# Graph layer with a normalised adjacency and a layer norm: far tiles' row sums on ScalarE, an earlier split, four columns kept in the first rows

## Chip, cores and metric

One core of one Trainium2 chip. The metric is the time of one execution on the device in microseconds, the median of the runs shown; lower is better.

## Reference, cut to what matters

```python
# x (8192, 128) f32, adj (8192, 8192) f32, sparse values but stored dense
deg = jnp.sum(adj, axis=1)
d = deg ** (-0.5)
d = jnp.where(jnp.isinf(d), 0.0, d)
out = (d[:, None] * adj * d[None, :]) @ (x @ weight) + bias
y = layernorm(x + out)          # over 128 channels, no scale or shift
```

## The kernel before, in words

The adjacency is cut into 16 by 16 tiles of 512 x 512, 1 MiB each. The host lays each out transposed, 8 KB in each of 128 partitions (`adj_t`), so one load is one stretch of memory. A product (row, column) multiplies such a tile by the scaled support of its column, d * (x @ weight), and adds into a PSUM bank of its row; there are 256 products. The support of column j is known only when row j of the adjacency is summed whole, as its degree is needed. So the work goes in 16 steps and a last one, and step i sums row i and makes the products that row i - 1 has released.

**Which tiles are loaded twice.** Row i's tiles from the diagonal on (columns i to 15) are summed before their columns' factors exist. Those up to `REACH[i]` columns beyond the diagonal (`waiting`, L45) stay in SBUF until their product. The others (`far`, L48) are summed, dropped and loaded again for their product in the last step. The tiles left of the diagonal are loaded once, for the product; that product's row sum comes as one more row of the same matmul, since the support's first column holds ones (L569). With the REACH of before there are 84 far tiles, so 340 loads of a tile.

**The order** is written out by a planner (`step`, L80). A step has: x @ weight of the row (L713), one lower product (`HEAD`), then six (`MID`) with the chain of the row before between them, then the rest. The chain is: `fold` (L413), degree matmuls (L724), copy of the degree (L439), power on GpSimd (L545), `guard` (L444, L447), `scale` (L580), and for split columns the factor's two parts (L586 on ScalarE, L454 on VectorE). Behind it come the products of column i - 1, with the tiles to be summed spread between the products. `LOOK[i]` says how many rows below row i the lower products of step i may reach: with a larger number more are made, and loaded, in the early steps. Every engine walks this one list in order and takes what is its own; SyncE issues the loads in the list's order.

**Two kinds of product.** A plain one is four fp32 matmuls of 512 columns (`multiply`, L745; the profile has two records for each). A split one first has ScalarE round the tile to fp32r (`round_tile`, tile_hi, L597), then VectorE take the rest (`rest_of_tile`, tile_lo, L462), then TensorE run twelve matmuls: tile_hi by both parts of the factor (L757, L758) and tile_lo by the high part (L762). Products are split from step `SPLIT_FROM` on, for columns from `PLAIN` on: before 180 are split and 76 plain. tile_lo is written over the tile itself.

**The row sums** of tiles from the diagonal on are VectorE adds of whole tiles, 128 x 2048 (`add_tile`, L411), then `fold` adds the four quarters (L421, L426), adds the bank's row of ones' sums (L431), and four groups of small matmuls by ones turn it into degrees.

**Buffers.** There are 24 of 8 KB a partition: 3 which later become tile_hi (`tile_by_hi`), 13 of their own (`OWN`, two of which become tile_hi in the last step), 8 which the factors take over two columns at a time (`tile_by_factors`). A load gets the buffer that comes free first; SyncE waits for what last used it (L374): a product, or an add. At the end, rows 13 to 15 and then the second turn of rows 0 to 12 are finished one by one (banks copied or added to what was parked in memory, turned back by L775, residual, squares, power, store); `row_of` (L54) gives their order.

Of the kernel before, what the change touches and what calls it, by code (L numbers as in the profile page):

```python
# [5 lines left out]
def normalized_adjacency_layernorm(nc, adj_t, x, x_t, weight, bias, parked, out):  # L6
# [14 lines left out]
    P = 128  # L21
# [9 lines left out]
    OWN = 13  # L31
    HI = 3
    HEAD, MID = 1, 6
    SPLIT_FROM = 8
    PLAIN = 2
    AHEAD, AHEAD_SECOND = 1, 2
    ROWS = 4
    MORE_HI = 2
    CHAIN_AT = [0, 1, 2, 3, 4, 5]
    LOOK = [0,1,2,2,2,2,2,2,2,2,2,2,2,2,1,0]  # L40
    REACH = [3,3,3,3,3,3,3,2,2,2,2,2,2,2,1,0]
# [8 lines left out]

    FIRST_DONE = min(i for i in range(NT) if not far(i))
    TURNS = NT + FIRST_DONE

    def row_of(turn):  # L54
        return turn if turn < NT else turn - NT if turn < NT + 2 else TURNS + 1 - turn
# [15 lines left out]
    def summed(i):  # L71
        return far(i)[::-1] + waiting(i)[::-1]
# [7 lines left out]
    def step(i):  # L80
# [11 lines left out]
        if i < NT:  # L92
            upper = [("sum", i, j) for j in summed(i)]
# [6 lines left out]
        chain += [("factor", i - 1, 0)] if i >= SPLIT_FROM and i > PLAIN else []  # L100
# [13 lines left out]
        if i == SPLIT_FROM - 1:  # L114
            for j in range(PLAIN, i):
                last = max(n for n, item in enumerate(items) if item[0] == "product" and item[2] == j)
                items.insert(min(last + 3, len(items)), ("factor", j, 0))
# [5 lines left out]
    split = [(t, j) for s in plan[SPLIT_FROM:] for what, t, j in s if what == "product" and j >= PLAIN]  # L123
# [5 lines left out]
    def with_fetches(items):  # L129

        got = []
        for what, t, j in items:
            if what == "product":
                n = product_no[t, j]
                ahead = 0 if n < first_ahead else AHEAD if n < first_second else AHEAD_SECOND
                for p in products[len(fetched):n + ahead + 1]:
# [13 lines left out]
                     for j in range(NT)}  # L150

# [38 lines left out]
    for n, (what, t, j) in enumerate(order):  # L190
        if what == "sum" and j in far(t):
            key, until, after = (t, j), n + 1, ("sum", added_by(t, j))
        elif what == "sum" or (what == "fetch" and (t >= NT or j < t)):
            key, until, after = (t, j), place["product", t, j], ("product", product_no[t, j] + 1)
        elif what == "xw":
            loads.append(("x", t, 0, None))
            continue
        else:
            continue
# [35 lines left out]
    with ExitStack() as ctx:  # L235
# [34 lines left out]
        zeros = sb("zeros", [P, KB])  # L270
        degree = sb("degree", [P, KB])
# [43 lines left out]
        added = sem("added")  # L315
        multiplied = sem("multiplied")
# [26 lines left out]
        rows_of = x.rearrange("(t p k) c -> t p k c", k=KB, p=P)  # L343
        out_rows = out.rearrange("(t p k) c -> t p k c", k=KB, p=P)
# [14 lines left out]
        def _(sp):  # L359
            sp.dma_start(w_in[:, :], weight[:, :]).then_inc(weight_loaded, 16)  # L360
            for key, t, j, after in loads:
                if key == "x":
                    if t >= 1:
                        sp.wait_ge(xw_product, t)
                    sp.dma_start(xt_in[:, :], x_t[t]).then_inc(xt_loaded, 16)
                    continue
                if after is not None:
                    what, count = after
                    if what == "product":
                        sp.wait_ge(multiplied, count)  # L370
                    else:
                        sp.wait_ge(added, count)
                slot = slot_of[key]
                sp.dma_start(tiles[slot][:, :].rearrange("p (k r) -> p k r", k=KB),  # L374
                             adj_t[row_of(t), j]).then_inc(tile_loaded[slot], 16)

        @block.vector
        def _(dve):
# [54 lines left out]

            def add_parts(i):

                dve.wait_ge(degree_product, i + 1)
                if i >= 1:
                    dve.wait_ge(powered, i)
                nc.vector.tensor_copy(degree[:, :], degree_ps).then_inc(degree_ready, 1)  # L439
# [117 lines left out]
        def _(act):  # L557
# [40 lines left out]

            def park(r):
# [9 lines left out]
            def work(what, t, j):  # L609
# [3 lines left out]
                elif what == "save":  # L613
                    save_xw(t)
                elif what == "scale":
# [208 lines left out]
```

## Time and profile before

| | |
|---|---|
| median of 3 runs | 955.18 us (954.85 to 956.12) |
| the profiled execution, its own time | 956.24 us |
| its span, first to last instruction | 954.4 us |
| granted TensorE clock, mean | 0.96 |
| TensorE busy | 825.5 us, 86% |
| VectorE busy | 772.3 us, 81% |
| ScalarE busy | 438.1 us, 46% |
| moved by DMA | 376.69 MB, 395 GB/s in the mean |

How to read it: the durations below come from the one profiled execution. A matmul's end is modelled, so the records of TensorE overlap, and its pace is read from one start to the next. In rows of instructions the columns are start, duration (both in us), engine, line, operation, output<-input, shapes and count, then in brackets the idle time before it and what ended it. SPq is SyncE's DMA queue.

### The profile page before, as it was taken

To read this page: it belongs to the slowest core of one execution; us is meant where nothing else is said; L and a number is where in the kernel's file an instruction comes from. 1 tells how busy PE (TensorE), PEld (TensorE's weight loads), DVE (VectorE), ACT (ScalarE), POOL (GpSimd) and SP (SyncE) were. 2 spreads that over 40 slices of the span, in tenths; PEclk is the share of its full clock that TensorE was granted. 3 is DMA by queue.
4 is the path that set the end of the run, shared out by engine and by line. 5 is a ranking of instruction groups with operands and counts; after the bars stand their busy time and mean duration, and the time that the engine had idled before them with its cause. 6 is when DMAs were issued, how large, how long until landed. Compare 5 with 4: busy or idle time off the path is not lost. (4 is left out here: it accounts for less than half of the span.)

```text
span 954.4 us, 8740 instructions
## 1 busy us (share of the span) xinstructions
PE 825.5 (86%) x3088; PEld 565.7 (59%) x3088; DVE 772.3 (81%) x623; ACT 438.1 (46%) x515; POOL 76.4 (8%) x38
## 2 busy tenths in 40 slices
PE   0035858797989999989899999999999999999995
PEld 0012323343434444758586878778888888888774
DVE  5987676665545356999989898989999999999995
ACT  0000000000000011737375656576769788888886
POOL 0000000000000000001010101010110112222222
PEclk9986979798989999999999999999999999999998
DMA  8999999999999999999999999999888999999971
GB/s 359 421 421 421 422 421 421 421 421 423 421 420 400 423 422 422 421 421 420 422 374 413 422 419 405 383 413 407 323 328 327 386 418 418 418 417 418 418 294 44
DMA packets 60090, 376.69 MB, mean 395 GB/s; under 512 B 6672, under 2 KB 7056, under 8 KB 16528
## 3 DMA queue, kind: packets, MB, share of 16 engines
q1 hardware_dynamic: 51408, 360.80, 91.9%
q10 hardware_dynamic: 8640, 15.34, 4.3%
q8 instruction: 25, 0.41, 0.2%
q14 instruction: 17, 0.14, 0.0%
HBM read 368.51 MB, written 7.60 MB: 394 GB/s over the span
## 5 line engine op out<-in xcount | busy, mean ns | idle before, releaser
L462 DVE TENSOR_TENSOR tile_lo<-tile,tile_hi 128x2048 fp32r<-128x2048 f32 x166 | 375.4, 2286 | 21.5 <-ACT tile_hi L597 21.0
L597 ACT ACTIVATE tile_hi<-tile 128x2048 fp32r<-128x2048 f32 x166 | 312.2, 1912 | 79.2 <-PE acc L758 43.9
L757 PE MATMUL acc<-tile_hi,factors 128*128 128x512 f32 x720 | 282.8, 393 | 0.0
L758 PE MATMUL acc<-tile_hi,factors 128*128 128x512 f32 x720 | 280.5, 390 | 0.0
L411 DVE TENSOR_TENSOR sums<-sums,tile 128x2048 f32<-128x2048 f32 x87 | 199.2, 2290 | 27.2 <-DMA tile<-adj_t 25.8
L762 PE MATMUL acc<-tile_lo,factors 128*128 128x512 f32 x664 | 179.0, 391 | 7.4 <-DVE tile_lo L462 7.3
L745 PE MATMUL acc<-tile,scaled 128*128 128x512 f32 x368 | 171.2, 618 | 15.2 <-DMA tile<-adj_t 15.2
L758 PEld LDWEIGHTS acc<-tile_hi,factors 128*128 128x128 f32 x720 | 135.3, 188 | 27.5
L757 PEld LDWEIGHTS acc<-tile_hi,factors 128*128 128x128 f32 x720 | 135.2, 188 | 27.6
L762 PEld LDWEIGHTS acc<-tile_lo,factors 128*128 128x128 f32 x664 | 123.8, 188 | 37.3 <-DVE tile_lo L462 11.8
L745 PEld LDWEIGHTS acc<-tile,scaled 128*128 128x128 f32 x368 | 71.2, 198 | 104.2 <-issue 83.6
L571 ACT ACTIVATE scaled<-turned 128x508 f32<-128x508 f32 x16 | 9.5, 593 | 248.8 <-PE turned L713 248.8
L745 PE MATMUL acc<-tile_by_factors,scaled 128*128 128x512 f32 x144 | 80.0, 714 | 31.0 <-DMA tile_by_factors<-adj_t 21.5
L545 POOL TENSOR_TENSOR d<-degree,minus_half 128x4 f32<-128x4 f32 x16 | 32.0, 2001 | 714.3 <-DVE degree L439 714.3
L745 PEld LDWEIGHTS acc<-tile_by_factors,scaled 128*128 128x128 f32 x144 | 32.4, 231 | 74.1 <-issue 48.8
L439 DVE COPY degree<-turned 128x4 f32<-128x4 f32 x16 | 2.5, 156 | 74.0 <-PE turned L724 74.0
L745 PE MATMUL acc<-tile_by_hi,scaled 128*128 128x512 f32 x96 | 45.9, 627 | 13.8 <-DMA tile_by_hi<-adj_t 13.8
L713 PE MATMUL turned<-w_in,xt_in 128*128 128x128 f32 x128 | 18.9, 295 | 44.4 <-DMA xt_in<-x_t 44.4
L553 POOL TENSOR_TENSOR rstd<-variance,minus_half 128x4 f32<-128x4 f32 x16 | 43.7, 2732 | 158.9 <-DVE variance L500 158.9
L580 ACT ACTIVATE scaled<-scaled,d 128x127 f32<-128x127 f32 x64 | 20.4, 389 | 69.3 <-DVE d L447 69.2
L713 PEld LDWEIGHTS turned<-w_in,xt_in 128*128 128x128 f32 x128 | 18.2, 208 | 48.9 <-DMA xt_in<-x_t 44.7
L745 PEld LDWEIGHTS acc<-tile_by_hi,scaled 128*128 128x128 f32 x96 | 19.0, 202 | 38.7 <-issue 22.7
(57 smaller groups left out, 410.2 us busy)
## 6 DMA issues: line engine op xcount, KB each, us to landing
tile<-adj_t SPq DMA_DIRECT2D x296, 1024.0 KB, 13.2
tile_by_factors<-adj_t SPq DMA_DIRECT2D x32, 1024.0 KB, 17.4
tile_by_hi<-adj_t SPq DMA_DIRECT2D x12, 1024.0 KB, 21.3
xt_in<-x_t SPq DMA_DIRECT2D x16, 256.0 KB, 15.3
xt_in<-parked ACTq DMA_DIRECT2D x13, 256.0 KB, 10.2
sums<-x ACTq DMA_DIRECT2D x8, 256.0 KB, 7.6
scaled<-x ACTq DMA_DIRECT2D x8, 256.0 KB, 7.7
out<-sums ACTq DMA_DIRECT2D x8, 256.0 KB, 7.9
```

Source lines behind the costliest of these rows:

```text
L411: nc.vector.tensor_tensor(sums[:, :], before, tile(i, j), ALU.add).then_inc(added, 1)
L462: nc.vector.tensor_tensor(tile_lo[slot_of[t, j]][:, :], tile(t, j), tile_hi[hi_of[n]][:, :].bitcast(f32), ALU.subtract).then_inc(lo_ready, 1)
L545: nc.gpsimd.tensor_tensor(d[:, i, :], degree[:, :], minus_half[:, :], ALU.pow).then_inc(powered, 1)
L553: nc.gpsimd.tensor_tensor(rstd[:, e % ROWS, :], variance[:, e % ROWS, :], minus_half[:, :], ALU.pow).then_inc(rstd_ready, 1)
L571: nc.scalar.activation(scaled[:, i, 0, :, 1:C], xw_ps[:, :, 1:C], ACT.Copy).then_inc(xw_saved, 1)
L580: nc.scalar.activation(scaled[:, i, 0, k, 1:C], scaled[:, i, 0, k, 1:C], ACT.Copy, scale=d[:, i, k:k + 1]).then_inc(scaled_ready, 1)
L597: nc.scalar.activation(tile_hi[hi_of[n]][:, :], tile(t, j), ACT.Copy).then_inc(hi_ready, 1)
L713: last = nc.tensor.matmul(xw_ps[:, k, :], xt_in[:, k * P:(k + 1) * P], w_in[:, :], start=True, stop=True)
L745: mm = nc.tensor.matmul(bank, scaled[:, j, 0, k, :], tile(t, j)[:, k * TILE:(k + 1) * TILE], start=(first and k == 0), stop=(last and k == ...
L757: nc.tensor.matmul(bank, lo, moving, start=(first and k == 0), stop=False, skip_group_check=again)
L758: mm = nc.tensor.matmul(bank, hi, moving, start=False, stop=False, skip_group_check=again)
L762: mm = nc.tensor.matmul(bank, factors[:, j, 1, k, :], tile_lo[slot][:, k * TILE:(k + 1) * TILE], start=False, stop=(last and k == KB - 1), ...
```

## The change

The row sums of far tiles of rows 6 to 11 go from VectorE to ScalarE. The host passes the adjacency in its own layout too. A far part is a stretch of up to 2048 columns of every fourth row: four parts (k = 0 to 3) per stretch, 128 partitions each, summed along the row by an activation with an accumulator straight into degrees (`far_sum`). Rows 6 and 7 have six far tiles, so four parts of 2048 and four of 1024 columns; row 8 five, four of 2048 and four of 512; row 9 four of 2048; row 10 four of 1536; row 11 four of 1024. The parts of a row are joined by small adds on VectorE, and the degree is the matmuls' result plus that sum.

Products are split from step 6 instead of 8, and column 1 is split too from step 9 on. The lookahead is one in steps 1 to 7, where it was two from step 2 on; rows 0 to 2 keep four columns beyond the diagonal instead of three. There are two more buffers (26), for which the scratch space of descriptors made in software is cut down. In the second turn three rows (0 to 2) come ahead of the reversed ones instead of two. The diff, cut to its core:

```diff
     BANKS = 7
-    OWN = 13
+    OWN = 15
     HI = 3
     HEAD, MID = 1, 6
-    SPLIT_FROM = 8
-    PLAIN = 2
+    SPLIT_FROM = 6
+    PLAIN = [2,2,2,2,2,2,2,2,2,1,1,1,1,1,1,1,1]
     AHEAD, AHEAD_SECOND = 1, 2
...
     MORE_HI = 2
+    LEAD = 3
     CHAIN_AT = [0, 1, 2, 3, 4, 5]
-    LOOK = [0,1,2,2,2,2,2,2,2,2,2,2,2,2,1,0]
-    REACH = [3,3,3,3,3,3,3,2,2,2,2,2,2,2,1,0]
+    LOOK = [0,1,1,1,1,1,1,1,2,2,2,2,2,2,1,0]
+    REACH = [4,4,4,3,3,3,3,2,2,2,2,2,2,2,1,0]
+    BY_ROWS = range(6,12)
...
         return [j for j in range(i, NT) if j - i > REACH[i]]
+    def by_rows(i):
+        return i in BY_ROWS and len(far(i)) > 0
+    def far_parts(i):
+        return [(k, a, min(CELLS, N - a)) for a in range(far(i)[0] * TILE, N, CELLS) for k in range(KB)]
     FIRST_DONE = min(i for i in range(NT) if not far(i))
...
     def row_of(turn):
-        return turn if turn < NT else turn - NT if turn < NT + 2 else TURNS + 1 - turn
+        return turn if turn < NT else turn - NT if turn < NT + LEAD else TURNS + LEAD - 1 - turn
     def waited_for(j):
...
     def summed(i):
-        return far(i)[::-1] + waiting(i)[::-1]
+        return ([] if by_rows(i) else far(i)[::-1]) + waiting(i)[::-1]
     def lower_step(row, col):
...
         if i < NT:
-            upper = [("sum", i, j) for j in summed(i)]
+            upper = [("far", i, n) for n in range(len(far_parts(i)) if by_rows(i) else 0)]
+            upper += [("sum", i, j) for j in summed(i)]
         items = [("xw", i, 0)] if i < NT else []
...
                  ("scale", i - 1, 0)]
-        chain += [("factor", i - 1, 0)] if i >= SPLIT_FROM and i > PLAIN else []
+        chain += [("factor", i - 1, 0)] if i >= SPLIT_FROM and i > PLAIN[i] else []
         between = []
...
         items += between + body[:at] + parks + body[at:]
-        if i == SPLIT_FROM - 1:
-            for j in range(PLAIN, i):
-                last = max(n for n, item in enumerate(items) if item[0] == "product" and item[2] == j)
+        if SPLIT_FROM - 1 <= i < NT:
+            for j in range(PLAIN[i + 1], i if i < SPLIT_FROM else min(i, PLAIN[i])):
+                uses = [n for n, item in enumerate(items) if item[0] == "product" and item[2] == j]
+                last = max(uses) if uses else len(items) // 2
                 items.insert(min(last + 3, len(items)), ("factor", j, 0))
...
     product_no = {p: n for n, p in enumerate(products)}
-    split = [(t, j) for s in plan[SPLIT_FROM:] for what, t, j in s if what == "product" and j >= PLAIN]
+    split = [(t, j) for i in range(SPLIT_FROM, NT + 1) for what, t, j in plan[i]
+             if what == "product" and j >= PLAIN[i]]
     split_no = {p: n for n, p in enumerate(split)}
...
                      for j in range(NT)}
+    far_no = {(i, c): n for n, (i, c) in enumerate([(i, c) for what, i, c in order if what == "far"])}
     adds_before, n = [], 0
...
     for n, (what, t, j) in enumerate(order):
-        if what == "sum" and j in far(t):
+        if what == "far":
+            key, until, after = ("far", t, j), n, ("far", far_no[t, j] + 1)
+        elif what == "sum" and j in far(t):
             key, until, after = (t, j), n + 1, ("sum", added_by(t, j))
...
                         sp.wait_ge(multiplied, count)
+                    elif what == "sum":
+                        sp.wait_ge(added, count)
                     else:
-                        sp.wait_ge(added, count)
+                        sp.wait_ge(far_summed, count)
                 slot = slot_of[key]
-                sp.dma_start(tiles[slot][:, :].rearrange("p (k r) -> p k r", k=KB),
-                             adj_t[row_of(t), j]).then_inc(tile_loaded[slot], 16)
+                if key[0] == "far":
+                    k, a, width = far_parts(t)[j]
+                    sp.dma_start(tiles[slot][:, 0:width], adj_rows[t, :, k, a:a + width]
+                                 ).then_inc(tile_loaded[slot], 16)
+                else:
+                    sp.dma_start(tiles[slot][:, :].rearrange("p (k r) -> p k r", k=KB),
+                                 adj_t[row_of(t), j]).then_inc(tile_loaded[slot], 16)
         @block.vector
...
                                             ).then_inc(added, 1)
+            joined_before = [sum(len(far_parts(r)) // KB - 1 for r in range(i) if by_rows(r)) for i in range(NT)]
             def add_parts(i):
+                if by_rows(i):
+                    parts = len(far_parts(i))
+                    dve.wait_ge(far_summed, far_no[i, parts - 1] + 1)
+                    for c in range(1, parts // KB):
+                        nc.vector.tensor_tensor(far_sum[:, 0, :], far_sum[:, 0, :], far_sum[:, c, :], ALU.add
+                                                ).then_inc(far_joined, 1)
+                        dve.wait_ge(far_joined, joined_before[i] + c)
                 dve.wait_ge(degree_product, i + 1)
...
                     dve.wait_ge(powered, i)
-                nc.vector.tensor_copy(degree[:, :], degree_ps).then_inc(degree_ready, 1)
+                if by_rows(i):
+                    nc.vector.tensor_tensor(degree[:, :], degree_ps, far_sum[:, 0, :], ALU.add
+                                            ).then_inc(degree_ready, 1)
+                else:
+                    nc.vector.tensor_copy(degree[:, :], degree_ps).then_inc(degree_ready, 1)
             def guard(i):
...
                 nc.scalar.activation(tile_hi[hi_of[n]][:, :], tile(t, j), ACT.Copy).then_inc(hi_ready, 1)
+            def sum_far(i, c):
+                wait_loaded(act, ("far", i, c))
+                if c == 0 and far_no[i, c]:
+                    act.wait_ge(degree_ready, i)
+                k, a, width = far_parts(i)[c]
+                row = tiles[slot_of["far", i, c]][:, 0:width]
+                nc.scalar.activation(row, row, ACT.Copy, accum_out=far_sum[:, c // KB, k:k + 1]).then_inc(far_summed, 1)
             def park(r):
...
     nt, kb = n // tile, tile // part
-    adj = np.asarray(adj)
+    adj = np.ascontiguousarray(adj)
     x = np.ascontiguousarray(x)
...
     arrays = {
-        "adj_t": adj_t, "x": x, "x_t": x_t,
+        "adj_t": adj_t, "adj": adj, "x": x, "x_t": x_t,
         "weight": np.ascontiguousarray(L0_gnn_weight), "bias": np.ascontiguousarray(L0_gnn_bias),
     }
-    nc = bacc.Bacc("TRN2", target_bir_lowering=False, num_devices=1)
+    nc = bacc.Bacc("TRN2", target_bir_lowering=False, num_devices=1, dynamic_dma_scratch_size=256)
     aps = {name: nc.dram_tensor(name, a.shape, mybir.dt.from_np(a.dtype), kind="ExternalInput").ap()
...
     out = nc.dram_tensor("out", (n, c), mybir.dt.float32, kind="ExternalOutput").ap()
-    normalized_adjacency_layernorm(nc, aps["adj_t"], aps["x"], aps["x_t"], aps["weight"], aps["bias"],
+    normalized_adjacency_layernorm(nc, aps["adj_t"], aps["adj"], aps["x"], aps["x_t"], aps["weight"], aps["bias"],
                                    parked, out)
```

## Rows read from the trace of the kernel before

**Rows 1.** Windows: stretch, busy us (records) of five engines, granted clock, DMA share, GB/s

```profile
24.00:480.00 456.00, 362.21 (x1028) 192.07 (x1029) 322.85 (x192) 80.39 (x106) 12.54 (x10) 0.93 1.01 420
480.00:744.00 264.00, 262.12 (x1154) 209.39 (x1153) 243.23 (x144) 179.69 (x138) 16.72 (x7) 1.00 0.95 383
744.00:912.00 168.00, 167.59 (x762) 137.88 (x761) 160.70 (x224) 144.36 (x205) 36.47 (x15) 1.00 1.02 414
...
72.00:96.00 24.00, 13.81 (x26) 6.26 (x27) 16.68 (x10) 0.42 (x1) 0.00 (x0) 0.63 1.01 420
696.00:720.00 24.00, 24.00 (x116) 20.11 (x115) 22.05 (x15) 17.59 (x17) 2.99 (x1) 1.00 0.81 313
```

**Rows 2.** Waits of SyncE's DMA queue: us in total, times, longest

```profile
SPq L374 <- PE acc L762: 378.0, 146, 6.0
...
SPq L374 <- DVE sums L411: 96.3, 44, 6.1
```

**Rows 3.** Timeline of TensorE, L713: starts of steps 1, 8 to 10, 13 to 15

```profile
46.47 1.86 PE L713 MATMUL turned<-w_in,xt_in 128*128 128x128 f32 x7 [38.40 <-DMA xt_in<-x_t]
...
372.07 1.05 PE L713 MATMUL turned<-w_in,xt_in 128*128 128x128 f32 x8
...
419.67 0.49 PE L713 MATMUL turned<-w_in,xt_in 128*128 128x128 f32 x3
...
469.52 1.06 PE L713 MATMUL turned<-w_in,xt_in 128*128 128x128 f32 x8
...
518.48 1.05 PE L713 MATMUL turned<-w_in,xt_in 128*128 128x128 f32 x8
...
615.29 1.05 PE L713 MATMUL turned<-w_in,xt_in 128*128 128x128 f32 x8
...
667.52 1.05 PE L713 MATMUL turned<-w_in,xt_in 128*128 128x128 f32 x8
...
702.02 1.05 PE L713 MATMUL turned<-w_in,xt_in 128*128 128x128 f32 x8
```

**Rows 4.** Timeline of TensorE: two plain products, two split ones, each behind another

```profile
300.62 3.60 PE L745 MATMUL acc<-tile_by_hi,scaled 128*128 128x512 f32 x8
304.05 7.03 PE L745 MATMUL acc<-tile,scaled 128*128 128x512 f32 x16
...
631.25 1.07 PE L762 MATMUL acc<-tile_lo,factors 128*128 128x512 f32 x4
...
633.97 1.07 PE L762 MATMUL acc<-tile_lo,factors 128*128 128x512 f32 x4
```

**Rows 5.** Timeline of TensorE: L762 standing still before tile_lo

```profile
409.83 1.20 PE L762 MATMUL acc<-tile_lo,factors 128*128 128x512 f32 x4 [1.38 <-DVE tile_lo L462]
...
414.23 1.19 PE L762 MATMUL acc<-tile_lo,factors 128*128 128x512 f32 x4 [1.39 <-DVE tile_lo L462]
...
913.67 1.21 PE L762 MATMUL acc<-tile_lo,factors 128*128 128x512 f32 x4 [0.81 <-DVE tile_lo L462]
```

**Rows 6.** Groups of instructions: count, busy us, mean ns, idle before

```profile
L462 DVE TENSOR_TENSOR tile_lo<-tile,tile_hi 128x2048 fp32r<-128x2048 f32 x166 | 375.4, 2286 | 21.5 <-ACT tile_hi L597 21.0
L597 ACT ACTIVATE tile_hi<-tile 128x2048 fp32r<-128x2048 f32 x166 | 312.2, 1912 | 79.2 <-PE acc L758 43.9
...
L411 DVE TENSOR_TENSOR sums<-sums,tile 128x2048 f32<-128x2048 f32 x87 | 199.2, 2290 | 27.2 <-DMA tile<-adj_t 25.8
```

**Rows 7.** Timeline of TensorE: a plain product after a long wait

```profile
73.82 6.54 PE L745 MATMUL acc<-tile_by_hi,scaled 128*128 128x512 f32 x8 [12.98 <-DMA tile_by_hi<-adj_t]
```

**Rows 8.** Timeline of ScalarE: Squares with an accumulator, one behind another

```profile
947.01 0.40 ACT L651 ACTIVATE scaled<-scaled,total 128x128 f32<-128x128 f32 x1 [0.41 <-DVE scaled L493]
947.32 0.19 ACT L651 ACTIVATION_READ_ACCUMULATOR scaled<-scaled,total 128x1 f32 x1
947.41 0.38 ACT L651 ACTIVATE scaled<-scaled,total 128x128 f32<-128x128 f32 x1
```

**Rows 9.** DMA issues: count, KB each, median us from issue to landing

```profile
tile<-adj_t SPq DMA_DIRECT2D x296, 1024.0 KB, 13.2
...
w_in<-weight SPq DMA_DIRECT2D x1, 64.0 KB, 2.7
```

**Rows 10.** Cores: span and mean granted clock

```profile
core 0: 954.4 us, clock 0.960
```

More of the change, by code:

```diff
@@ L3, with normalized_adjacency_layernorm @@
 from contextlib import ExitStack
-def normalized_adjacency_layernorm(nc, adj_t, x, x_t, weight, bias, parked, out):
+def normalized_adjacency_layernorm(nc, adj_t, adj, x, x_t, weight, bias, parked, out):
     f32 = mybir.dt.float32
@@ L270, in normalized_adjacency_layernorm @@
         zeros = sb("zeros", [P, KB])
+        far_sum = sb("far_sum", [P, 3, KB])
         degree = sb("degree", [P, KB])
@@ L315, in normalized_adjacency_layernorm @@
         added = sem("added")
+        far_summed = sem("far_summed")
+        far_joined = sem("far_joined")
         multiplied = sem("multiplied")
@@ L343, in normalized_adjacency_layernorm @@
         rows_of = x.rearrange("(t p k) c -> t p k c", k=KB, p=P)
+        adj_rows = adj.rearrange("(t p k) c -> t p k c", k=KB, p=P)
         out_rows = out.rearrange("(t p k) c -> t p k c", k=KB, p=P)
@@ L614, in work @@
                     save_xw(t)
+                elif what == "far":
+                    sum_far(t, j)
                 elif what == "scale":
```

## Prediction

> **What bounds the kernel now.** I read the windows first [rows 1]. From 24 to 480 us the DMA share is 1.01 at 420 GB/s, whatever the engines do; TensorE meanwhile has stretches of 13.81 of 24 us. At 421 GB/s a tile (1.0486 MB) is 2.49 us of transfer, and that is the pace of the first half. From 480 to 744 us the rate is 383 GB/s, at the lowest 313, while TensorE is busy for 262 of 264 us: there the loads wait for TensorE, and 264 x (1 - 383/421) = 24 us of transfer go unused. SyncE's queue agrees: it waits 378.0 us behind L762, the last matmuls of split products, and 96.3 us behind the adds [rows 2]. From 744 to 912 both are full. The chain of waits holds only the last 21 us, so it can't price this change.
>
> Second, where each step of the plan begins: its x @ weight matmuls, L713 [rows 3]. Steps 1 to 8 take from 46.5 to 419.7, 373 us, and their loads (17, 19, five times 18 and 19 tiles by the plan, and 0.25 a step for x_t) are 145 + 2 = 147 tiles, 366 us of transfer: the pace of the loads. Step 13 lasts 52.2 us. TensorE has there 16 split products at 2.72 us, from one L762 group to the next [rows 4], and 2 plain ones at 3.43, from one group of eight records to the next [rows 4]: 43.5 + 6.9 = 50.4, which leaves 1.9 for the two groups of small matmuls. So in the back half TensorE is the bound, and a product less is 2.72 us less.
>
> Third, between the two: at the end of steps 8 and 9 TensorE stands still 0.9 to 1.4 us before each L762, waiting for tile_lo [rows 5]. VectorE alternates a tile_lo and an add there, 2.29 us each, overlapping to a pitch of 2.20, so a pair takes 4.40 us (409.83 to 414.23) where TensorE wants 2.72. Four such products are 6 us lost in step 8, and as many in step 9; step 10 has 2 us. In step 8 it costs nothing, since the queue is full. Step 9 lasts 49.8 us against 45.4 of loads and 44.2 of TensorE, step 10 49.0 against 46.9 of TensorE: there it costs.
>
> **The change, part by part.** The counts come from writing out the plan's lists with the old and the new constants.
>
> Loads: four columns kept in rows 0 to 2 take three far tiles out, 84 to 81, so 340 tiles become 337, 7.5 us less transfer. The last step has 70 products for 73, as those three are made earlier.
>
> Lookahead one until row 7 moves loads later: steps 1 to 7 take 17, 17, 17, 17, 17, 18, 17 tiles (120 for 126), step 8 takes 25 for 19. By the end of step 8 both plans have loaded 161. Step 8 so begins 6 x 2.49 = 14.9 us earlier, at 357.1, and its loads last 25.25 x 2.49 = 62.9. TensorE has 17 split and 4 plain products, 46.2 + 13.7 + 1.9 = 61.8, just under; VectorE 17 tile_lo and 2 adds, 42 us and some 5 of small work; ScalarE 17 roundings of 1.91 and 5 tiles' worth of sums [rows 6], 42 and some 4. Step 9 begins at 357.1 + 62.9 = 420.0, as now. Steps 2 to 5 have 5, 7, 9 and 11 plain products, 17 to 38 us under 43 of loads. The granted clock falls there (0.63 in one stretch [rows 1]), and a product after a long DMA wait takes 6.54 us, about twice as long [rows 7]; nine would be 59. But steps 4 and 5 now, with 10 and 11 products, go at load pace, so I take 0, bounds 0 and 4.
>
> Splitting from row 6, and column 1 from step 9: 208 split products for 180. In steps 6 and 7 the loads hide it: in step 6 TensorE falls to 10 x 2.72 + 2 x 3.43 + 1.9 = 36 us under 45, VectorE (10 tile_lo, 3 adds) is at 29, ScalarE (10 roundings, 6 tiles' sums) at 31. From step 9 on one product a step gets 3.43 - 2.72 = 0.71 us shorter, 3.5 us in all. The factor pairs of columns 2 to 5 come one or two steps earlier and column 1's is one more; they are small and lie beside the loads.
>
> Far sums on ScalarE: 26 adds leave VectorE (6, 6, 5, 4, 3, 2 in steps 6 to 11). In come 36 activations with a sum, 26 tiles' worth at 1.91 us, the copy of the same width [rows 6]. A read of the accumulator follows each, as behind each Square now, where its 0.19 us is mostly hidden [rows 8]: 0 to 0.2 each, I take 0. VectorE keeps two adds a step. Two waits are new: VectorE's, ahead of the degree, for the row's last far part, with tile_lo queued behind it, and ScalarE's, ahead of a row's first part, for the degree of the row before. Both ask for work that stands before the sums, or before the products of column i - 1, in the same list, so I take 0. ScalarE has the pairs instead: a rounding and a far part are 3.8 us against 2.72, four wide ones in step 8, four in step 9, four of three quarters in step 10: 1.1, 1.1 and 0.6 us too long each. In step 8 now the pairs are seven adds, some 10 us too long, and 6 us of stall came of it, so the buffers ahead took up 4. I take 1.5 us, bounds 0 and 9.
>
> The DMA side: 36 loads for 26 tiles. SyncE mostly waits [rows 2], so ten more issues are free. But each holds a whole buffer. With 26 buffers for 24, I count for every load the tiles ahead of it when its buffer comes free: at least 4 to 4.5 in steps 6 and 7, for 7 and 8 now, and 6 in step 8 now, where the rate held; from step 9 on they are 10 in the mean for 8.5. A tile takes 13.2 us from issue to landing behind others, the 64 KB of the weight alone 2.7 [rows 9]. Four tiles ahead are 10 us, and some 7 pass from landing to the end of a split product (1.91 + 2.29 + 2.72), so it is thin. I take 2 us lost in steps 6 and 7, bounds 0 and 8. Short transfers as such are cheap: from 744 to 912 us x, parked and out move in 256 KB pieces among the tiles, and the rate is 414 instead of 420 [rows 1].
>
> A rule speaks against this part: the Trainium skill (DMA: Bandwidth & Descriptors, Measured) wants transfers of 1 MiB or more and lists 341 GB/s at 1 MB. The trace doesn't agree where several are in flight, with its 420 at 1 MiB. By 341, an estimate, the 21 tiles' worth of far loads in steps 6 to 9 would take 12 us longer.
>
> **The sum.** Step 9 begins at 419.7 and lasts 18.25 x 2.49 = 45.4 by its loads (TensorE 43.4): 465.1. Steps 10 to 13 go by TensorE, with 15, 15, 16 and 17 split, one plain and 1.9 us each: 46.1 + 46.1 + 48.9 + 51.6 = 192.7, so step 14 begins at 657.8, and with 1.5 for ScalarE's pairs at 659.3, for 667.5 now. Step 14 is unchanged, 34.5: 693.8. From step 15 to the end it is 954.4 - 702.0 = 252.4 now [rows 3, 10], less three products, 8.2: 244.2, so 938.0. (If VectorE sets the pace, being busy 160.7 of 168 us [rows 1], they are 6.6.) With the 2 us of loads the span is 940.0, 14.4 less. The profiled execution has 954.4 of span and 956.24 of time, 1.1 over the median of 955.18; from the median, 955.18 - 14.4 = **940.8**.
>
> **The rivals.** A: this forecast, 66%. B: the loads are the bound to the end, and only the three tiles count: 955.2 - 7.5 = 947.7. For it speaks the share of 1.02 from 744 to 912, against it the 24 unused us before that. 11%. C: ScalarE's in-order queue binds in steps 8 to 10, as behind a far part the next rounding waits, and TensorE behind it. With nothing absorbed it is 4.4 + 4.4 + 2.4 = 11 us for 1.5: 951. 10%.
>
> D, slower than before: the row-wise loads run slow. They read 8 KB or less from rows 128 KB apart, where a tile now is one stretch of memory, and nothing in this trace reads so. In steps 6 to 9, which go at load pace, they are 21 tiles, 52 us. At 331 GB/s instead of 421 they take 14 us more and the gain is gone; so does half a microsecond idle on each of their 28 loads. At a whole one it is 28 us: 969. Against it: the queue holds about five loads, so that one's start hides behind another. 8%. By the Trainium skill's 341 GB/s (DMA: Bandwidth & Descriptors, Measured), an estimate, this case would end within 3 us of no change.
>
> E: more gain, as the loads don't run short, no pair stalls, and two more buffers take the late stalls at 913 too [rows 5]: 934. 5%.
>
> **How the numbers follow.** About 0.2%, 2 us, is what a measurement of this kernel can tell from no change. The range takes in A with its bounds and B: from 934 (nothing lost in loads, pairs or late stalls) to 950. C's upper part, D and what I have not seen lie outside, 2 in 10. Faster: A, B, E and nearly all of C, 88%. Same: 4%. Slower: 8%.
>
> **What would show it.** L713 of step 8 near 357, of step 9 near 420, of step 14 near 659. If step 9 is past 425, look at the rate in steps 6 to 8: under 415 the loads went short. No gaps ahead of L762 at the end of steps 9 and 10. A DMA share still below 1 between 600 and 744. Wrong it would be with a low rate wherever far parts load (D), or ScalarE idle for nothing but its queue ahead of stalled L757 in steps 8 to 10 (C).

## The result and the profile after

| | before | changed |
|---|---|---|
| median | 955.38 us (954.85 to 956.12, 4 runs) | 948.88 us (947.31 to 951.3, 4 runs) |
| ratio, 95% interval | | 0.9936 (0.9924 to 0.9949) |
| profiled execution, its own time | 956.24 us | 947.31 us |
| its span | 954.4 us | 945.5 us |

The change gains 6.5 us, less than half of the 14.4 forecast; 948.9 lies inside the range, near its upper end. The profiled execution of the changed kernel is the fastest of its four, so its trace has to explain some 5.5 us of span over the 940.0 of the sum, and the median is 8.1 over 940.8.

The windows of the changed kernel, in the columns of [rows 1]:

```profile
24.00:480.00 456.00, 353.09 (x1166) 214.35 (x1167) 338.19 (x202) 172.88 (x192) 13.08 (x9) 0.93 1.01 418
480.00:744.00 264.00, 260.99 (x1164) 212.69 (x1163) 241.37 (x144) 194.18 (x157) 19.94 (x7) 0.99 0.98 397
744.00:912.00 168.00, 167.74 (x764) 138.29 (x762) 160.73 (x225) 145.80 (x212) 36.29 (x15) 1.00 0.99 403
240.00:360.00 120.00, 106.43 (x383) 68.02 (x382) 88.87 (x53) 71.50 (x77) 4.02 (x2) 0.99 1.00 410
```

The first half is still at the pace of the loads, the DMA rate still falls behind 480 us, and from 240 to 360 us, which takes in steps 6 and 7, it is 410 GB/s, under the 418 of the kernel before in the same window. TensorE is busy for 19.5 us less in all (806.0 for 825.5 us by the page), yet the end comes only 8.9 earlier. Where each step begins, L767 here, which answers to [rows 3]:

```profile
356.31 1.06 PE L767 MATMUL turned<-w_in,xt_in 128*128 128x128 f32 x8
...
420.28 1.16 PE L767 MATMUL turned<-w_in,xt_in 128*128 128x128 f32 x8 [0.18 <-DMA xt_in<-x_t]
...
469.76 1.06 PE L767 MATMUL turned<-w_in,xt_in 128*128 128x128 f32 x8
...
517.49 1.06 PE L767 MATMUL turned<-w_in,xt_in 128*128 128x128 f32 x8
...
663.93 1.05 PE L767 MATMUL turned<-w_in,xt_in 128*128 128x128 f32 x8
...
698.43 1.05 PE L767 MATMUL turned<-w_in,xt_in 128*128 128x128 f32 x8
```

Against the sum: step 8 at 356.3 (forecast 357.1), step 9 at 420.3 (420.0 by the loads), step 10 at 469.8 (465.1), step 14 at 663.9 (659.3), step 15 at 698.4 (693.8). Steps 11 to 14 last 46.1, 48.8, 51.5 and 34.5 us, each to 0.1 as worked out. So the excess comes in two places: step 9 lasts 49.5 us for 45.4 and step 10 47.7 for 46.1, and from step 15 to the end it is 247.1 us for 244.2. Less the 2 us that the forecast had down for the loads, and that did not show up in this execution, that is the 5.5 us. Beside the kernel before, step 9 is hardly shorter (49.5 for 49.8): of the 8.9 us of span, 3.6 are had by the start of step 14 and 5.3 come behind step 15. The timeline of TensorE shows both, in the same columns as [rows 5]:

```profile
429.60 1.05 PE L778 MATMUL turned<-ones,folded 128*128 128x1 f32 x8 [1.36 <-DVE folded L461]
...
451.60 1.07 PE L816 MATMUL acc<-tile_lo,factors 128*128 128x512 f32 x4
...
454.73 1.21 PE L816 MATMUL acc<-tile_lo,factors 128*128 128x512 f32 x4 [0.16 <-DVE tile_lo L505]
...
458.43 1.20 PE L816 MATMUL acc<-tile_lo,factors 128*128 128x512 f32 x4 [0.16 <-DVE tile_lo L505]
...
462.12 1.19 PE L816 MATMUL acc<-tile_by_factors_lo,factors 128*128 128x512 f32 x4 [0.16 <-DVE tile_by_factors_lo L505]
...
468.73 1.20 PE L816 MATMUL acc<-tile_lo,factors 128*128 128x512 f32 x4 [0.87 <-DVE tile_lo L505]
...
516.46 1.20 PE L816 MATMUL acc<-tile_lo,factors 128*128 128x512 f32 x4 [1.33 <-DVE tile_lo L505]
...
737.50 1.05 PE L778 MATMUL turned<-ones,folded 128*128 128x1 f32 x8 [1.69 <-DVE folded L461]
...
740.76 1.91 PE L816 MATMUL acc<-tile_lo,factors 128*128 128x512 f32 x4
...
744.68 1.07 PE L816 MATMUL acc<-tile_lo,factors 128*128 128x512 f32 x4
```

A kind of wait that I had not priced: the degree matmuls, L778, wait for `folded` at 429.60 and at 737.50. After the second the next product takes 3.92 us from one L816 to the next instead of 2.72. The windows of that stretch say why:

```profile
732.00:736.00 4.00, 3.81 (x17) 2.82 (x15) 4.00 (x3) 4.00 (x4) 0.00 (x0) 1.00 0.68 264
736.00:740.00 4.00, 2.50 (x15) 2.22 (x16) 3.93 (x5) 3.30 (x2) 0.00 (x0) 0.98 1.01 416
740.00:744.00 4.00, 4.00 (x12) 3.13 (x11) 4.00 (x3) 0.00 (x0) 2.00 (x1) 0.59 0.48 145
```

Behind four microseconds with TensorE busy for only 2.50, the granted clock is 0.59 in the mean of the next four, so for most of them it is at the 1.2 GHz level. In this execution the wait and the slow product together hold TensorE up by 2.9 us. Two kernels further down have the same wait without the low clock, and lose as much behind step 15.

ScalarE's pairs last what the forecast took for them. Its timeline in step 9 of the changed kernel has a rounding (L640) and a far part (L649) in 3.70 us, 446.75 to 450.45, and the read of the accumulator is hidden but for 0.1, as in [rows 8]:

```profile
446.75 1.90 ACT L640 ACTIVATE tile_hi<-tile 128x2048 fp32r<-128x2048 f32 x1
448.56 1.90 ACT L649 ACTIVATE tile<-tile 128x2048 f32<-128x2048 f32 x1
450.36 0.18 ACT L649 ACTIVATION_READ_ACCUMULATOR tile<-tile 128x1 f32 x1
450.45 1.90 ACT L640 ACTIVATE tile_hi<-tile 128x2048 fp32r<-128x2048 f32 x1
```

They do stall TensorE. In the rows of step 9 above, three products take 3.13, 3.70 and 3.69 us from one L816 to the next (451.60 to 462.12) where a split product wants 2.72: the pitch of ScalarE's pairs. VectorE's tile_lo waits for tile_hi there, 1.4 us each time:

```profile
452.38 2.29 DVE L505 TENSOR_TENSOR tile_lo<-tile,tile_hi 128x2048 fp32r<-128x2048 f32 x1 [1.41 <-ACT tile_hi L640]
456.08 2.29 DVE L505 TENSOR_TENSOR tile_lo<-tile,tile_hi 128x2048 fp32r<-128x2048 f32 x1 [1.40 <-ACT tile_hi L640]
```

So step 9 loses 2.4 us to the pairs, some 1.7 at the fold and some 1.2 in its last products. Step 10 has no such stretch; it loses 1.5 us in its last product (516.46).

And the row-wise loads are not slow. Of the DMA issues of the changed kernel, beside [rows 9], the 1 MiB ones land in about the same time whichever way they read:

```profile
tile<-adj_t SPq DMA_DIRECT2D x274, 1024.0 KB, 14.7
...
tile<-adj SPq DMA_DIRECT2D x16, 1024.0 KB, 14.5
```

That ends rival D, and with it the Trainium skill's 341 GB/s at 1 MB (DMA: Bandwidth & Descriptors, Measured) as a figure for this stream: from 240 to 360 us, with 17 of the 36 far loads issued in it, the rate is 410 here and 419 in the kernel of the next section that orders them better, and from 360 to 420 us, with seven more, it is 420.

### The profile page after: what moved, and what is told of

Same layout as the page of the kernel before. It is cut to its first block and busy times, and to the rows that moved or that the text cites. A ratio compares the mean times of both kernels' runs of the same rounds, so it can differ in the third digit from the quotient of the medians.

```text
span 945.5 us, 9112 instructions
## 1 busy us (share of the span) xinstructions
PE 806.0 (85%) x3200; PEld 584.7 (62%) x3200; DVE 777.8 (82%) x629; ACT 539.3 (57%) x616; POOL 76.8 (8%) x38
## 5 line engine op out<-in xcount | busy, mean ns | idle before, releaser
L505 DVE TENSOR_TENSOR tile_lo<-tile,tile_hi 128x2048 fp32r<-128x2048 f32 x190 | 430.3, 2287 | 58.0 <-ACT tile_hi L640 56.5
L640 ACT ACTIVATE tile_hi<-tile 128x2048 fp32r<-128x2048 f32 x190 | 358.1, 1911 | 94.7 <-DMA tile<-adj_t 33.8
L811 PE MATMUL acc<-tile_hi,factors 128*128 128x512 f32 x832 | 330.2, 397 | 8.8 <-ACT tile_hi L640 7.1
L812 PE MATMUL acc<-tile_hi,factors 128*128 128x512 f32 x832 | 324.7, 390 | 0.0
L816 PE MATMUL acc<-tile_lo,factors 128*128 128x512 f32 x760 | 206.1, 393 | 4.2 <-DVE tile_lo L505 3.9
L811 PEld LDWEIGHTS acc<-tile_hi,factors 128*128 128x128 f32 x832 | 156.6, 188 | 46.5 <-issue 12.9
L812 PEld LDWEIGHTS acc<-tile_hi,factors 128*128 128x128 f32 x832 | 156.6, 188 | 32.6 <-issue 1.2
L816 PEld LDWEIGHTS acc<-tile_lo,factors 128*128 128x128 f32 x760 | 142.0, 188 | 39.6 <-DVE tile_lo L505 10.3
L441 DVE TENSOR_TENSOR sums<-sums,tile 128x2048 f32<-128x2048 f32 x65 | 149.0, 2292 | 5.1 <-DMA tile<-adj_t 3.5
L799 PE MATMUL acc<-tile,scaled 128*128 128x512 f32 x232 | 110.4, 625 | 25.7 <-DMA tile<-adj_t 25.7
L799 PE MATMUL acc<-tile_by_factors,scaled 128*128 128x512 f32 x88 | 47.6, 696 | 14.6 <-DMA tile_by_factors<-adj_t 8.2
L767 PE MATMUL turned<-w_in,xt_in 128*128 128x128 f32 x128 | 19.1, 297 | 44.9 <-DMA xt_in<-x_t 44.9
L649 ACT ACTIVATE tile<-tile 128x2048 f32<-128x2048 f32 (+3 forms) x36 | 51.3, 1427 | 0.8 <-ACT whole_t L657 0.8
L767 PEld LDWEIGHTS turned<-w_in,xt_in 128*128 128x128 f32 x128 | 18.1, 208 | 49.3 <-DMA xt_in<-x_t 46.0
L505 DVE TENSOR_TENSOR tile_by_factors_lo<-tile_by_factors,tile_hi 128x2048 fp32r<-128x2048 f32 x18 | 40.9, 2288 | 7.8 <-ACT tile_hi L640 7.8
## 6 DMA issues: line engine op xcount, KB each, us to landing
tile<-adj_t SPq DMA_DIRECT2D x274, 1024.0 KB, 14.7
tile<-adj SPq DMA_DIRECT2D x16, 1024.0 KB, 14.5
```

What stands on the lines that cost most here:

```text
L441: nc.vector.tensor_tensor(sums[:, :], before, tile(i, j), ALU.add).then_inc(added, 1)
L505: nc.vector.tensor_tensor(tile_lo[slot_of[t, j]][:, :], tile(t, j), tile_hi[hi_of[n]][:, :].bitcast(f32), ALU.subtract).then_inc(lo_ready, 1)
L640: nc.scalar.activation(tile_hi[hi_of[n]][:, :], tile(t, j), ACT.Copy).then_inc(hi_ready, 1)
L649: nc.scalar.activation(row, row, ACT.Copy, accum_out=far_sum[:, c // KB, k:k + 1]).then_inc(far_summed, 1)
L767: last = nc.tensor.matmul(xw_ps[:, k, :], xt_in[:, k * P:(k + 1) * P], w_in[:, :], start=True, stop=True)
L799: mm = nc.tensor.matmul(bank, scaled[:, j, 0, k, :], tile(t, j)[:, k * TILE:(k + 1) * TILE], start=(first and k == 0), stop=(last and k == ...
```

## Experiments

All times are medians; each run was measured beside the kernel before, at 954.7 to 955.3 us in all of them. An interval reaches 0.8 to 1.6 us to either side, so medians of two versions that lie less than about 2 us apart do not settle by themselves which is faster. Steps are read from one trace of each version. Every edit is to the changed kernel except where said otherwise.

### Undoing one part each

**Far sums back on VectorE.** `BY_ROWS = range(0, 0)`.

> The changed kernel with the far sums of rows 6 to 11 back on VectorE, all else as changed. Theory P (ScalarE's pairs of a rounding and a far part, and the adds left over at the end of a step, took back part of the gain in steps 9 and 10): VectorE's pairs cost more than ScalarE's, 4.4 us for 3.7, so 6 to 9 us over the changed kernel's 948.9, 955 to 958. Theory Q (the shortfall is lost transfer from the short row-wise loads): without them the loads of steps 6 to 9 keep 421 GB/s and this is no slower than the changed kernel, 945 to 949.

Measured: 955.55 us (954.88 to 956.18, 11 runs), ratio 1.0002 (0.9994 to 1.0011), 6.7 over the changed kernel. All of the change's gain hangs on this part: without it the other parts together gain nothing. The short loads are not what spoils it: without them the rate from 240 to 360 us is 405 GB/s. Where the 6.7 us lie is not where the forecast had them. This kernel's step 9 begins at 426.1, 5.9 us later than in the changed kernel, as TensorE waits for tile_lo in steps 6 and 7, 3.1 and 3.7 us at the longest. Step 9 is as long in both (49.6 and 49.5), and steps 10 and 11 are 3.2 us longer together.

**The split as before.**

```diff
-    SPLIT_FROM = 6
-    PLAIN = [2,2,2,2,2,2,2,2,2,1,1,1,1,1,1,1,1]
+    SPLIT_FROM = 8
+    PLAIN = [2]*17
```

> The changed kernel with the split from step 8 and for columns from 2 on, as before. Theory P: the five products of column 1 cost 3.5 us more on TensorE from step 9 on, the split of steps 6 and 7 lies beside loads and is worth 0: 952. A rival (the early split keeps TensorE ahead in steps 6 and 7, where now 13 plain products fill a step): 956 or more.

Measured: 945.87 us (945.13 to 947.09, 4 runs), ratio 0.9902 (0.9889 to 0.9915). Both expectations were wrong: 3 us *faster*. The part that the forecast had down for a gain of 3.5 us costs 3. This kernel's trace has neither wait for `folded`, and from step 15 to the last L816 it takes 231.8 us, where the changed kernel takes 234.3.

**Three columns kept in rows 0 to 2**, `REACH` as before.

> The changed kernel with three columns kept in rows 0 to 2, as before: 340 tiles loaded and 73 products in the last step. By the forecast 7.5 to 8.2 us slower than the changed kernel, 956.5. A rival, that the kept columns cost buffers early which gives part back: 950 to 953.

Measured: 952.86 us (950.89 to 954.7, 8 runs), ratio 0.9973 (0.9963 to 0.9984), 4.0 over the changed kernel for 7.5 to 8.2 expected. That is in the rival's range, but its mechanism does not show: step 15 begins at 698.2 us, as in the changed kernel (698.4). This version happens not to have the wait at 737 us, which further down is worth 2.0 us. Beside the two kernels without that wait in this section and the next, which split from step 8, it takes 252.9 us from step 15 to the end for 244.7: the 8.2 us of the forecast. What takes back the remaining 2 us of the medians is not known.

**The lookahead alone, in the kernel before**, `LOOK = [0,1,1,1,1,1,1,1,2,2,2,2,2,2,1,0]`.

> The kernel before with the lookahead of one in steps 1 to 7 alone. The forecast says it moves nothing by itself: step 9 begins at 420 either way, though step 8 now holds 17 split products and 7 adds on VectorE, 55 us and small work under 65 of loads: 955. Rival: step 8's VectorE pairs make it later, 958 to 962.

Measured: 956.52 us (955.3 to 958.78, 11 runs), ratio 1.0016 (1.0007 to 1.0024). By itself it costs about 1.3 us; step 9 begins at 417.3 but lasts 51.2 us for 49.8.

### Which half of the split does it

**Split from step 6, column 1 plain**, `PLAIN = [2]*17`.

> The changed kernel with the split from step 6 kept, but column 1 plain throughout, as before. Theory K (column 1's split does the harm: at the start of a step the second plain product covered the fold on VectorE, and without it TensorE stands still, and its clock may fall after that): about as the kernel with both undone, 945 to 947, and no wait of the degree matmuls for folded near 429 us. Theory L (the early split does it, through thin buffers and ScalarE's pairs in steps 6 and 7): about as the changed kernel, 948 to 950.

Measured: 948.09 us (946.2 to 948.95, 5 runs), ratio 0.9926 (0.9914 to 0.9939).

**Split from step 8, column 1 split from step 9**, `SPLIT_FROM = 8`.

> The changed kernel with the split from step 8, as before, but column 1 split from step 9. Theory K: 948 to 950, with the wait near 429 us. Theory L: 942 to 944, as the 3.5 us of column 1 would then be had in full.

Measured: 945.46 us (945.18 to 946.6, 4 runs), ratio 0.9905 (0.989 to 0.992). So it is the early split (theory L) that costs the time: 3.4 us with column 1 split, 2.2 with it plain. But L's second half fails too: column 1 brings 0.4 us and not 3.5. Theory K's sign was there all the same: with column 1 split the wait near 429 us stands in the changed kernel and here (1.37 us at 428.3, and the granted clock at 0.93 from 420 to 470 us, where the changed kernel has 1.00), and with column 1 plain it is gone in both. Step 9 is 47.3 and 47.5 us long without column 1's split, 49.5 and 50.5 with it; steps 11 to 13 give 0.7 us each back. The two cancel.

### What the early split costs, and the order of the sums

Writing out the plan's buffers gave the candidate. In the last step two more tile_hi buffers come in, and they lie over tile buffers that are lent to loads until then. Between the last product out of the first of these and its first rounding there are 10 products in the kernel before, 13 in the two kernels that split from step 8, and 2 in the changed one. ScalarE's timeline of the changed kernel has the wait that follows, for L816 and not, as one product before, for L812:

```profile
721.39 1.92 ACT L640 ACTIVATE tile_hi<-tile 128x2048 fp32r<-128x2048 f32 x1 [0.80 <-PE acc L812]
725.03 1.92 ACT L640 ACTIVATE tile_hi<-tile 128x2048 fp32r<-128x2048 f32 x1 [1.72 <-PE acc L816]
```

The tile_lo's behind it are late, VectorE's fold behind those, and TensorE waits at 737.5. The kernel with the split from step 6 and column 1 plain has the distance of 2 too, and ScalarE's wait of 1.72 us and TensorE's wait with it, but no low clock behind them, as its timeline and its window show:

```profile
739.20 1.05 PE L778 MATMUL turned<-ones,folded 128*128 128x1 f32 x8 [1.68 <-DVE folded L461]
...
740.00:744.00 4.00, 4.00 (x20) 3.33 (x20) 4.00 (x4) 1.01 (x1) 0.30 (x1) 1.00 0.74 301
```

It takes 247.0 us from step 15 to the end, the changed kernel 247.1, and the two that split from step 8 take 244.7. So the late buffer costs some 2.4 us there whether the clock falls or not.

**The remedy**, which changes which buffer a load gets:

```diff
-            return place["fetch", t, j]
+            return place["fetch", t, j] - (8 if slot >= HI else 0)
```

> The changed kernel with the two extra tile_hi buffers of the last step given back eight items of the list earlier. Theory: ScalarE's wait for the last product in one of them (1.72 us at 725 us) goes, with it the wait of the degree matmuls at 737.5 and the clock's fall behind it, 2 to 3 us: 946. Rival: the wait goes but the load that has to go elsewhere comes late, no change: 949.

Measured: 946.9 us (943.86 to 947.91, 5 runs), ratio 0.991 (0.9895 to 0.9926). There are 6 products between now, the waits at 725 and 737 us are gone, and from step 15 to the last L816 it is 231.4 us, to the end 244.2, as the forecast had it. Up to step 13 this kernel's list of loads is that of the changed kernel, load by load, yet its trace has 399 GB/s from 240 to 360 us for 410, and step 9 begins at 422.8 for 420.3. So one plan's front half can differ by 2.5 us between two executions.

**Far parts and sums mixed** in a row's list, where the changed kernel has all far parts first:

```diff
-            upper += [("sum", i, j) for j in summed(i)]
+            upper = spread(upper, [("sum", i, j) for j in summed(i)]) if upper else [("sum", i, j) for j in summed(i)]
```

> The changed kernel with a row's far parts and its sums laid out mixed in the list instead of the far parts first and the sums behind them. Theory P (the adds bunched at the step's end, with tile_lo between them, make the fold late in steps 9 and 10): steps 9 and 10 shorter by 2 to 4 us together, 945 to 947. Rival (only the number of instructions per product counts): no change, 948 to 950.

Measured: 944.09 us (942.62 to 944.66, 4 runs), ratio 0.9884 (0.9871 to 0.9898), 4.8 under the changed kernel, more than expected. Step 9 is 46.8 us for 49.5, in theory P's direction; step 10 stays at 47.7. The three stretched products of step 9 are gone: one of 3.89 us, behind a late tile_lo, stands in their place, and the wait for `folded` is 0.62 us for 1.36. So it is ScalarE's pairs as much as the late fold that mixing mends. But step 6 is shorter as well, 41.4 for 43.9, and that is another mechanism. The far parts of half size no longer stand in a row, each holding a whole buffer, and the fewest tiles ahead of a load rise from 4 to 5 in step 6 and from 4.5 to 6.5 in step 7. That the deeper lead is what shortens step 6 is argued from the plan. The window of this kernel over the stretch that had 410 GB/s, and 399 in the second trace:

```profile
240.00:360.00 120.00, 107.86 (x386) 70.00 (x386) 90.77 (x56) 73.56 (x78) 4.02 (x2) 0.97 1.01 419
```

**Both together.**

> The changed kernel with far parts and sums mixed and the two late tile_hi buffers given back eight items earlier. Theory: both gains add, 944.1 for the mixing less 2 to 2.5 for the wait at 737 us, 941.5 to 942.5; from step 15 to the last product 231.5 us for 235.0. Rival: the time is had back elsewhere, 943.5 or more.

Measured: 941.84 us (940.53 to 943.65, 4 runs), ratio 0.9867 (0.9855 to 0.988). They add: this is the fastest version, with the two under "In the mended kernel" level to it, 7.0 us under the changed kernel. From step 15 to the last L816 it takes 232.3 us for the 235.0 of the mixed kernel alone, 0.8 more than expected. The mixed kernel has the wait of 1.69 us too, at 733.73, and the granted clock behind it stays at 1.00.

**Two buffers fewer**, `OWN = 13`.

> The changed kernel with 24 buffers instead of 26. The fewest tiles ahead of a load when its buffer comes free falls from 4 to 3 in step 6 and from 4.5 to 3.5 in step 7. Theory S (thin buffers starve the queue there): the rate from 240 to 360 us falls from 410 to under 395 GB/s, step 9 begins 3 or more us later, and the room between last use and first rounding in the late tile_hi buffer is one product for two: 953 to 957. Rival (the queue is deep enough, buffers matter little): 949 to 951.

Measured: 960.84 us (957.61 to 962.47, 6 runs), ratio 1.0061 (1.0048 to 1.0075): 12 us slower than the changed kernel and slower than before. Theory S holds, by more than I gave it:

```profile
240.00:360.00 120.00, 105.25 (x363) 65.71 (x362) 84.66 (x51) 70.25 (x74) 6.12 (x2) 0.96 0.96 380
```

380 GB/s for 410; step 9 begins at 430.7, 10.4 us later, and the wait for `folded` in the last step has grown to 3.57 us. Not all of it is the rate: with this edit the distance of the late tile_hi buffer falls to 1 as well. With 24 buffers the whole change is slower than the kernel before.

**The chain one product later**, `CHAIN_AT = [0, 2, 3, 4, 5, 6]`, to cover the fold.

> The changed kernel with the degree matmuls and all that follows them in the chain one product later, so that with column 1 split the fold is covered as by the second plain product before. Theory K: the wait of the degree matmuls for folded in step 9 (1.36 us at 429.6) goes, and the clock's falls behind it; step 9 at 47.5 to 48 us for 49.5, the whole 946 to 947.5. Rival: the factor then comes a product too late and the wait returns ahead of column i - 1's products: 948 to 950.

Measured: 955.29 us (951.74 to 958.31, 12 runs), ratio 1.0004 (0.9992 to 1.0016), 6.4 *over* the changed kernel. The degree matmuls wait no more in step 9, but these do, in TensorE's timeline of this kernel:

```profile
435.72 1.21 PE L816 MATMUL acc<-tile_lo,factors 128*128 128x512 f32 x4 [1.72 <-DVE tile_lo L505]
...
759.94 0.50 PE L811 MATMUL acc<-tile_hi,factors 128*128 128x512 f32 x1 [3.33 <-DVE factors L497]
```

Step 9 lasts 49.9 us, no less. I read it so that VectorE itself is behind there, and it makes no odds to which of its results TensorE comes first. And a chain that ends later makes the factor late: there are waits for L497 in steps 8, 10, 11, 14 and the last, where the changed kernel has none. So the wait at 429.6 was not one of TensorE's order alone. What column 1's second plain product gives at the start of a step is 3.43 us in which VectorE owes no tile_lo.

### In the mended kernel

> The kernel of 941.8 us (far parts and sums mixed, late buffers given back earlier) with column 1 plain throughout. If column 1's split was only spoiled by what that kernel has mended, the forecast's 3.5 us show now: 945.3. If it takes VectorE's rest at the start of a step in any case (the second plain product is 3.4 us without a tile_lo), and gives back what it gains: 941 to 943, with the degree matmuls' wait near 427 us gone and steps 11 to 13 0.7 us longer each.

Edit: `PLAIN = [2]*17` in the kernel of 941.84. Measured: 942.05 us (940.97 to 942.79, 4 runs), ratio 0.9863 (0.9848 to 0.9878). The same time. TensorE's starts in this kernel give step 9 at 44.8 us and step 10 at 47.6:

```profile
419.72 0.49 PE L767 MATMUL turned<-w_in,xt_in 128*128 128x128 f32 x3
...
464.52 1.05 PE L767 MATMUL turned<-w_in,xt_in 128*128 128x128 f32 x8
...
512.13 1.05 PE L767 MATMUL turned<-w_in,xt_in 128*128 128x128 f32 x8
```

With column 1 split the two are 46.8 and 48.1. The 2.5 us that it loses there are what it gains in steps 11 to 13. It is worth nothing in any of three pairs of kernels (0.4, -0.8 and 0.2 us).

> The kernel of 941.8 us with the split from step 8 instead of 6 (and all tile_hi buffers given back eight items earlier). With the late buffer's wait mended in both, the early split is by the forecast worth nothing: 941 to 943. If early rounding costs through thinner buffers in steps 6 and 7 (5 and 6.5 tiles ahead for 5.5 and 7.5): 939 to 941. If it helps: 944.

Edit: `SPLIT_FROM = 8` in the kernel of 941.84, and the 8 items for every tile_hi buffer. Measured: 942.03 us (941.48 to 943.32, 4 runs), ratio 0.9866 (0.985 to 0.9883). With the late buffer mended the early split is worth nothing, as the forecast had it. The steps show a trade: step 6 is 2 us longer than with the early split (43.0 for 41.0), step 8 2.5 shorter (61.9 for 64.4).

## Why the prediction was wrong

**The bounds were read rightly.** Load pace to step 9, TensorE pace from step 11: steps 8 and 9 begin within 0.8 us of the forecast, and steps 11 to 14 last what the sum gives them to 0.1. Rivals B (loads bind to the end) and D (slow row-wise loads) are refuted by the trace. The far sums' move is worth 6.7 us: with the sums back on VectorE, products of 4.40 us for 2.72 return at the end of steps 9 and 10. But 5.5 us of the difference lie in steps 6 and 7 of that kernel, more than the 2.5 us by which two executions of one plan differed there, and step 9 of the changed kernel gained 0.3 us of the 4.4 forecast.

**Step that failed: column 1's split, 3.5 us.** "From step 9 on one product a step gets 0.71 us shorter" is true of TensorE alone, and seen in steps 11 to 13. What it leaves out is that the product also gains a tile_lo of 2.29 us on VectorE, where the fold of 2.6 us stands. I had counted VectorE's busy time in the step and not when it falls. Measured: steps 11 to 13 give 2.1 to 2.5 us and steps 9 and 10 take as much or more, 2.2 to 4.0; in the whole 0.4, -0.8 and 0.2 us, none of them clear of noise.

**Step that failed: "in steps 6 and 7 the loads hide it".** With the late buffer mended and the sums mixed it was worth nothing, as forecast. But the planner gives out buffers anew after any change, and a late tile_hi buffer came out two products from its last use, which I had at nothing. The wait of 1.7 us that follows is worth 2.0 and 2.3 us in the medians (946.9 for 948.9; 941.8 for 944.1), and 2.3 to 2.9 us from step 15 to the end in the traces. Nothing in the trace of before shows it; the plan's list of buffers does, and I had that list out for the loads only.

**Step that failed: ScalarE's pairs, 1.5 us, and the fold, for which there was no term.** Steps 9 and 10 lost 5.7 us against the sum (4.1 and 1.6), inside the bound of 9; 2.2 of them are column 1's, from the kernel with that column plain, so 3.5 stand against the 1.5. Most of it is in step 9, where the pairs alone took 2.4 us. The absorption of 4 us was read from step 8 of before, and in step 9 it was 1.5: four pairs at 1.0 us too long, less the 2.4. That is, I take it, because step 9 starts with tiles only just landing; ScalarE waits for tiles from DMA at 427.69 and 430.16. Rival C was the right mechanism for step 9 and not for step 10, where no product is stretched to the pairs' pitch. Of the 4.8 us that mixing brings, 2.7 are in step 9. The two new waits, put at nothing, cost nothing: VectorE is nowhere idle before the degree's add, and ScalarE for 0.8 us in all before the far parts.

**The thin buffers** were put at 2 us. The execution that was profiled shows nothing of it, as step 9 began where the sum had it without those 2 us; the other trace with the same loads began it 2.5 us later, and the two mixed kernels 1.2 and 1.5 us earlier. So 2 us was about right, and it may be part of what the median has over the traced execution.

**The kept columns** were put at 7.5 to 8.2 us and are 4.0 in the medians of this kernel, 2 of the difference from the late buffer's wait that the other kernel happens not to have. Behind step 15, where the forecast had them, they are 8.2 us once neither kernel has that wait.

Added up from the median: 940.8 is 8.1 short. Mixing takes out losses that I had at 3.5 us together (pairs and buffers), and the earlier return one that I had at nothing; they bring 7.0 and end at 941.8. That kernel lacks most of the 3.5 us of losses in my sum, and it lacks the 3.5 us of column 1 as well. The two cancel, so that 941.8 agrees with 940.8 is luck and no proof of the sum.

**Left open.** Two parts of the change were not undone by themselves in the changed kernel: the lookahead, and the third row ahead in the second turn. The changed kernel's executions lie 4.0 us apart (947.3 at a mean granted clock of 0.962, 951.3 at 0.952). The wait at 737 us is not the reason, as the kernel that mends it alone has executions 4.1 us apart. All six versions with the early split and the far parts first lie 2.8 to 6.6 us apart, the seven other versions of the changed kernel 1.3 to 3.1, and the two traces with the same loads up to step 13 differ before step 9. Only the second of those has a low clock in step 7 (0.50 from 312 to 316 us). Whether short waits of TensorE bring the clock down there, or the loads run late first, two traces do not show.

## What to carry to other kernels

When work is moved from a full engine, the gain is read from where in a step that engine is late, and so is the price of anything added to it: a matmul made cheaper by one more pass on VectorE is free only if it doesn't stand beside VectorE's chain. In a kernel whose buffers are given out by a planner, write out the distance between last use and next use of every buffer for the new plan, not only the counts of work; here a distance of 2 instead of 10 products cost 2 us. Mix short loads that hold a whole buffer among the long ones, and with them the work of the engine that reads them; here that was 4.8 us. Before a stage's start is compared between two versions, see how far it moves between two executions of one: 2.5 us here.

## What I had not expected of the hardware

A single wait of TensorE of 1.69 us was followed by a granted clock of 0.59 over 4 us, after windows at 1.00 from 288 us on, and the product in it took 3.92 us for 2.72. Waits of 1.68 and 1.69 us at the same place in two other kernels had a granted clock of 1.00 behind them. Loads of 8 KB pieces from rows 128 KB apart landed in 14.5 us in the median, where tiles in one stretch took 14.7. Two buffers of 8 KB a partition more or less, 24 for 26, were 12 us of 949.
